# Spectral mixing in a two-layer Fourier kernel: one transfer per coefficient half-block, the input stationary in TensorE, products turned back by VectorE

## The edit

Block b now holds the frequencies 8q + b, so that one transfer covers all 128 partitions for each half, two a block in place of eight, all issued by SP. The ring has five slots (two of them in the buffer of layer 1's weights, which are loaded after the fifth block is mixed). In the mixing, x is the stationary side and 128 columns of coefficients stream past it, 16 products a block; VectorE turns the products of each block back (`turn_products`), one more instruction a block. GpSimd and ScalarE share the scaling of x. VectorE turns the coefficients of block 0 ahead of the means, those of block 1 ahead of x. The last channel is loaded in two halves, `take` works in three parts, and layer 1's input comes from a few wide products and a turn (`input1`) in place of many narrow ones.

```diff
 def freq(q, b):
-    return 4 * b + q
+    return 8 * q + b
+RING = [RING0, RING0 + 1, RING0 + 2, NS, NS + 1]
+HEAD = 5
-        def load_w0(eng, b, quads):
+        def load_w0(eng, b):
             for f, src in enumerate((coeff_re, coeff_im)):
-                for q in quads:
-                    eng.dma_start(view(xres, w0_at(b, f), [[1, K0 * C]], 32, 32 * q),
-                                  src[:, freq(q, b)].rearrange("r x c -> r (x c)")).then_inc(s_w0[b][f], 16)
+                tile, at = w0_part(b, f)
+                part = bass.AP(tensor=src.tensor, offset=src.offset + b * K0 * C,
+                               ap=[[8 * K0 * C, 4], [K0 * K0 * C, 32], [1, K0 * C]])
+                eng.dma_start(tile[:, at:at + K0 * C], part).then_inc(s_w0[b][f], 16)
...
-            load_w1(sp, (0, 1))
...
+            for b in range(HEAD):
+                load_w0(sp, b)
+            sp.wait_ge(s_sqd, NSQ_D)
+            sp.dma_start(junk_d[:, :], col_inv).then_inc(s_ci, 16)
+            for b in range(HEAD, NB):
+                sp.wait_ge(s_mix, b - len(RING) + 1)
+                load_w0(sp, b)
+            sp.wait_ge(s_mix, len(RING))
+            load_w1(sp, range(4))
...
-            def mix(b):
-                pe.wait_ge(s_xbd, 4 * (b + 1))
-                for f in range(2):
-                    pe.wait_ge(s_tr, 2 * b + f + 1)
-                    for kx in range(K0):
-                        j, at = kx % 4, 64 * (kx // 4) + 8 * b
-                        last = nc.tensor.matmul(ymix[b][32 * j:32 * j + 32, at:at + 8],
-                                                xres[:, w0_at(b, f) + C * kx:w0_at(b, f) + C * kx + C],
-                                                view(xbd, 512 * (b % 2) + 16 * kx + 1 - f, [[4, 4], [1, 2]]),
-                                                start=(b in (0, 4, 6) and f == 0 and kx < 4), stop=(f == 1), skip_group_check=True)
...
+            def mix(b, f):
+                if f == 0:
+                    pe.wait_ge(s_xbd, 4 * (b + 1))
+                    pe.wait_ge(s_xbdp, 4 * (b + 1))
+                    if b >= 4:
+                        pe.wait_ge(s_turned, b - 3)
+                pe.wait_ge(s_tr, 2 * b + f + 1)
+                tile, at = w0_part(b, f)
+                for s in range(2):
+                    for g in range(4):
+                        xs = 512 * (b % 2) + 256 * f + 64 * g + 32 * s
+                        last = nc.tensor.matmul(ymix[b % 4][32 * g:32 * g + 32, P * s:P * s + P], xbd[:, xs:xs + 32],
+                                                view(tile, at + C * (16 * s + g), [[4 * C, 4], [1, C]]),
+                                                start=(f == 0 and s == 0), stop=(f == 1), skip_group_check=True)
...
+            def added_input1():
+                pe.wait_ge(s_low1, 1)
+                nc.tensor.matmul(lin[:, 0:K1 * C], con("add1", 0, P, 64), csb[0:64, 0:K1 * C], start=False, stop=False,
+                                 skip_group_check=True)
+                nc.tensor.matmul(lin[:, 0:C], con("add1_first", 0, P, 64), csb[0:64, 0:C], start=False, stop=False,
+                                 skip_group_check=True)
+                nc.tensor.matmul(lin[:, 0:C], con("add1_swap", 0, P, 64), view(csb, 1, [[2, NP], [-1, 2]], 64),
+                                 start=False, stop=True, skip_group_check=True).then_inc(s_yl, 1)
...
@@ ScalarE @@
+            def scale_x(b):
+                for q in range(2):
+                    for f in range(2):
+                        act_in, act_out = xt_of(q, b, f), xbd_of(q, b, f)
+                        copy(act_out, act_in, sv[32 * q:32 * q + 32, 7:8]).then_inc(s_xbd, 1)
+            def products(b):
+                act.wait_ge(s_turned, b + 1)
+                at = 256 * (b % 2)
+                copy(view(ym, 8 * b, [[256, 2], [64, 4], [1, 8]]), view(turned, at, [[P, 2], [40, 4], [1, 8]]))\
+                    .then_inc(s_ym, 1)
...
@@ VectorE @@
+            def turn_products(b):
+                dve.wait_ge(s_mix, b + 1)
+                if b >= 2:
+                    dve.wait_ge(s_ym, 2 * (b - 1))
+                nc.vector.transpose(turned[:, 256 * (b % 2):256 * (b % 2) + 256], ymix[b % 4][:, 0:256])\
+                    .then_inc(s_turned, 1)
...
-            wide()
+            wide_squares()
+            turn_w0(0)
+            wide_means()
             variance()
+            turn_w0(1)
             spectra_by_channel()
             for b in range(NB):
-                turn_w0(b)
+                if b >= 2:
+                    turn_w0(b)
+                if b:
+                    turn_products(b - 1)
...
+            input1()
...
@@ GpSimd @@
             def scale_x(b):
-                for q in range(4):
-                    part = slice(32 * q, 32 * q + 32)
-                    nc.gpsimd.tensor_scalar(view(xbd, 512 * (b % 2) + 4 * q, [[16, K0], [1, 3]], 32, 32 * q),
-                                            view(xt, b, [[32, K0], [8, 3]], 32, 32 * q), sv[part, 7:8], None,
-                                            ALU.mult).then_inc(s_xbd, 1)
+                for q in range(2, 4):
+                    for f in range(2):
+                        nc.gpsimd.tensor_scalar(xbd_of(q, b, f), xt_of(q, b, f), sv[32 * q:32 * q + 32, 7:8], None,
+                                                ALU.mult).then_inc(s_xbdp, 1)
```

More of the change, by code:

```diff
@@ L32 @@
     "col_dft": NW * 2 * K0, "ident": P, "take_c0": P, "take_c1": P, "take_s0": P, "take_s1": P, "center": P,
-    "mean": 1, "share": 1, "block": 4, "block_neg": 4, "first_half": 1, "not_first": 1, "swap": C, "quarter": 32,
-    "pick": 2 * K0, "pick0": 2 * K0, "arr": 4 * 2 * K1, "arr0": 4 * 2 * K1, "pair_sum": P,
+    "mean": 1, "share": 1, "block": 4, "first_half": 1, "not_first": 1, "swap": C,
+    "pick": 2 * K0, "pick_dc": 1, "own1": P, "add1": P, "add1_first": P, "add1_swap": P, "pair_sum": P,
     "row_inv": 2 * H,
@@ L98, in constants, with spec_row, conv_row, to @@
         put("mean", z(i, COS, 0), 0, 1 / GROUP)
-    for m in range(K1):
[L100 to L107, removed]
+    def spec_row(ky, v):
+        return row_of(ky // 8, v, ky % 8)
+    def conv_row(ky, ri):
+        return 8 * (ky % 8) + 2 * (ky // 8) + ri
+    def to(arr, m, v):
+        return 32 * arr + 2 * m + v
+    for m in range(K1):
+        for v in range(2):
+            put("own1", spec_row(m, RE + v), to(0, m, v), 1)
+            put("add1", conv_row(m, v), to(0, m, v), 1)
+        put("own1", spec_row(m, NEG_IM), to(1, m, 0), 1)
+        put("add1", conv_row(m, 1), to(1, m, 0), -1)
+        put("own1", spec_row(m, RE), to(1, m, 1), 1)
+        put("add1", conv_row(m, 0), to(1, m, 1), 1)
+        re, im = (row_of(n // 8, HIGH, n % 8) for n in (2 * m, 2 * m + 1))
+        for row, arr, v, sign in ((re, 2, 0, 1), (im, 2, 1, 1), (im, 3, 0, -1), (re, 3, 1, 1)):
+            put("own1", row, to(arr, m, v), sign)
+        re, im = (conv_row(K1 - m, ri) for ri in range(2))
+        for row, arr, v, sign in ((re, 2, 0, 1), (im, 2, 1, -1), (im, 3, 0, 1), (re, 3, 1, 1)):
+            put("add1_first", row, to(arr, m, v), sign)
+    put("add1_first", 1, to(0, 0, 1), -1)
+    put("add1_first", 1, to(1, 0, 0), 1)
+    for arr in range(2):
+        put("add1_swap", 0, to(arr, 0, arr), -1)
     t[:, AT["share"]] = 1 / GROUP
     t[:, AT["block"]:AT["block"] + 4] = part[:, None] // 32 == np.arange(4)
-    t[:, AT["block_neg"]:AT["block_neg"] + 4] = -t[:, AT["block"]:AT["block"] + 4]
     t[:, AT["first_half"]] = np.where(part < 32, 0.5, 1)
@@ L151 @@
 HALF = NP // 2
+TAKES = [0, HALF, NP - 1, NP]
+NSQ_D = C + 2
 NY = 6
@@ L156, with transfers @@
 ORDER = [*range(FIRST_KEPT, C), *range(FIRST_KEPT)]
+RING = [RING0, RING0 + 1, RING0 + 2, NS, NS + 1]
+HEAD = 5
 def ring(b):
-    return RING0 + b % NR
+    return RING[b % len(RING)]
+def transfers(c):
+    return 0 if c == C - 1 else 1
 SLOT = [(c if c < NS else c - NS) for c in ORDER[:NKEPT]]
@@ L170, in loads_before @@
     slot = SLOT[q]
-    first = len([c for c in range(C) if slot < NS and c % NS == slot])
+    first = sum(transfers(c) for c in range(C) if slot < NS and c % NS == slot)
     return first + len([n for n in range(NKEPT, q) if SLOT[n] == slot])
@@ L210, in two_layers @@
         xt = turn
+        turned = junk_a
         spec = sb("spec", 1024)
@@ L262, in xbuf, with w0_part, xt_of, xbd_of @@
             return w1[:, (slot - NS) * W_WIDTH:(slot - NS + 1) * W_WIDTH]
-        def w0_at(b, f):
-            return ring(b) * W_WIDTH + 1024 * f
+        def w0_part(b, f):
+            tile, slot = (xres, ring(b)) if ring(b) < NS else (w1, ring(b) - NS)
+            return tile, W_WIDTH * slot + K0 * C * f
+        def xt_of(q, b, f):
+            return view(xt, 8 * (RE - f) + b, [[32, 4], [128, 8], [8, 2]], 32, 32 * q)
+        def xbd_of(q, b, f):
+            return view(xbd, 512 * (b % 2) + 256 * f + 2 * q, [[64, 4], [8, 8], [1, 2]], 32, 32 * q)
         s_soon = sem("s_soon")
@@ L270, in two_layers @@
```

(233 more changed lines are left out.)

136 lines of the change are left out of this document (51 added, 85 removed).

## What the kernel has to compute

```python
# layer 0: group norm (16 groups of 2 channels), then per mode (i, j) of the lowest 32 x 32
Wc = einsum('or,rijc->oijc', proj, coeff_real) + 1j * einsum('or,rijc->oijc', proj, coeff_imag)
x_ft = rfftn(gn(x))
out_modes = einsum('bcij,oijc->boij', x_ft[:, :, :32, :32], Wc)
x = x + irfftn(out_modes padded, s=(512, 512))
# layer 1: group norm again, 12 x 12 low and 12 x 12 high modes, weights w1 and w2, on the 512 x 512 spectra
# lo = einsum('bixy,ioxy->boxy', ...), hi likewise
x = x + irfft2(lo and hi padded)
# x (8, 32, 512, 512), coeff_* (32, 32, 32, 32), proj (32, 32), w* (32, 32, 12, 12)
```

## Where the time went without the edit

| | |
|---|---|
| profiled execution, and the span of its slowest core | 334.48 us, 332.7 us |
| spans of the eight cores | 324.4 to 332.7 us |
| busy PE, DVE, ACT, POOL | 72%, 50%, 26%, 7% |
| moved, and mean rate over the span | 94.65 MB, 284 GB/s |
| rate in the last 15 of 40 slices, the page's GB/s row | 217 (the last), the others 286 to 392 GB/s |
| DMA share and rate of core 2, 142 to 150 us | 0.53, 120 GB/s |
| the same, 158 to 166 us | 0.94, 250 GB/s |
| the same, 182 to 190 us | 0.01, 2 GB/s |
| granted TensorE clock, 135 to 190 us | 0.50 |

### Profiler output for the unedited kernel

The page is one execution under the profiler, slowest core; times in us unless marked ns, Lnnn a source line. Parts: engine busy times, 40 slices in busy tenths (PEclk is TensorE's granted clock), DMA queues, the critical chain, the costliest instruction groups (busy, mean ns, idle before and its releaser), DMA issues.

```text
span 332.7 us, 6109 instructions; the slowest of 8 cores (324.4 to 332.7 us)
## 1 busy us (share of the span) xinstructions
PE 238.9 (72%) x2554; PEld 134.7 (40%) x2554; DVE 166.9 (50%) x256; ACT 86.3 (26%) x172; POOL 23.4 (7%) x44
## 2 busy tenths in 40 slices
PE   0769997989988772643745899999999779994000
PEld 0224443436434262643644735555554445552000
DVE  0223523523532204835410149999999679997000
ACT  2246855545755321000000111121212021210000
POOL 2000000000000005344510000000000000000000
PEclk9979999999999787555555569999999979998555
DMA  7999999999999999548956079999999999999995
GB/s 216 320 343 336 346 342 336 353 338 347 339 324 289 197 212 192 149 110 214 255 170 217 4 252 226 286 293 348 328 331 334 330 392 345 346 352 350 349 357 217
DMA packets 15435, 94.65 MB, mean 284 GB/s; under 512 B 2480, under 2 KB 2608, under 8 KB 5552
## 3 DMA queue, kind: packets, MB, share of 16 engines
q1 hardware_dynamic: 8880, 55.33, 54.2%
q10 hardware_dynamic: 6528, 38.93, 35.7%
HBM read 60.70 MB, written 33.55 MB: 283 GB/s over the span
## 4 chain that ended last, share of the span: by engine, by line
DMA 25%; PE 22%; issue 19%; DVE 14%; SPq 10%; ACTq 1%; ACT 1%; DVEq 0%
DMA xres<-in_x_dram 21%; DVE xres L879 12%; SPq L363 10%; DMA xres<-n_L_conv_coeff_real_dram 4%; PE pa L500 4%; PE pb L602 3%; PE pa L413 3%; DVE gs L871 2%; PE m L580 1%; PE m L500 1%; PE t L616 1%; PE pb L560 1%; PE t L617 1%; PE pa L616 1%; PE m L616 1%
## 5 line engine op out<-in xcount | busy, mean ns | idle before, releaser
L413 PE MATMUL pa<-xres,const 128*64 128x512 f32 x256 | 66.7, 645 | 25.1 <-DMA xres<-in_x_dram 25.1
L800 DVE SCALAR_TENSOR_TENSOR junk_d<-xres 128x1024 bf16<-128x1024 f32 x32 | 39.2, 1225 | 73.5 <-DMA xres<-in_x_dram 72.9
L668 ACT ACTIVATE gs<-pb 128x512 fp32r<-128x512 f32 x32 | 19.4, 605 | 96.4 <-PE pa L617 27.1
L413 PEld LDWEIGHTS pa<-xres,const 128*64 128x64 f32 x256 | 17.8, 145 | 50.7 <-issue 50.5
L602 PE MATMUL pb<-spec,zall 112*32 112x512 f32 x256 | 37.4, 660 | 0.7 <-issue 0.7
L677 ACT ACTIVATE junk_a<-xres 128x1024 bf16<-128x1024 f32 x32 | 33.7, 1055 | 6.3 <-DMA xres<-in_x_dram 5.8
L836 DVE STREAM_TRANSPOSE xres<-xres 128x1024 f32<-128x1024 f32 x16 | 19.3, 1233 | 18.9 <-DMA xres<-n_L_conv_coeff_real_dram 14.8
L500 PE MATMUL pa<-xbd,xres 128*32 128x8 f32 x768 | 12.2, 202 | 21.2 <-issue 14.8
L879 DVE TENSOR_TENSOR xres<-t,xres 128x512 f32<-128x512 f32 x40 | 25.7, 684 | 1.5 <-PE t L617 1.3
L871 DVE TENSOR_TENSOR gs<-pb,gs 64x512 fp32r<-64x512 f32 x32 | 22.2, 694 | 7.8 <-ACT gs L668 6.9
L879 DVE TENSOR_TENSOR xres<-pa,xres 128x512 f32<-128x512 f32 x40 | 25.7, 684 | 0.3
(11 more groups left out here) (106 smaller groups left out, 199.3 us busy)
## 6 DMA issues: line engine op xcount, KB each, us to landing
xres<-in_x_dram SPq DMA_DIRECT2D x44, 1024.0 KB, 31.4
out_dram<-xres ACTq DMA_DIRECT2D x28, 1024.0 KB, 28.8
xres<-n_L_conv_coeff_real_dram SPq DMA_DIRECT2D x16, 128.0 KB, 4.0
xres<-n_L_conv_coeff_imag_dram SPq DMA_DIRECT2D x16, 128.0 KB, 5.5
xres<-n_L_conv_coeff_real_dram ACTq DMA_DIRECT2D x16, 128.0 KB, 5.5
xres<-n_L_conv_coeff_imag_dram ACTq DMA_DIRECT2D x16, 128.0 KB, 5.8
w<-in_x_dram SPq DMA_DIRECT2D x2, 1024.0 KB, 8.7
out_dram<-xres ACTq DMA_DIRECT2D x4, 512.0 KB, 4.3
```

The lines of the kernel that those rows point to most:

```text
L413: last = nc.tensor.matmul(fa[s % 2][64 * i:64 * i + 64, :], con("row_dft", 64 * j, 64), xres[:, at:at + W], start=(j == 0), stop=(j == NJ ...
L800: nc.vector.scalar_tensor_tensor(junk_d[:, :].bitcast(BF16), xs, 1.0, xs, ALU.mult, ALU.mult, accum_out=sq[:, NP * (2 + n) + s:NP * (2 + n ...
```

## Expected

The prediction took the middle stage to bound the kernel where the change acts, since the second pass waits for all of it. 334 us, less 18 from mixing ending sooner, plus 1.5 lost behind it, gave about 317 us, range 309 to 326.

## Timing with the edit

The edit cost 10.4% of the run time.

The changed kernel took 368.84 us (median of four runs) against 334.11 us for the kernel before on the same chip: a ratio of 1.104, 95% interval 1.099 to 1.110. The profiled execution's slowest core had a span of 366.8 us, and the eight cores lie between 363.5 and 366.8 us, so no single core is to blame. Ratios compare fast executions alone; of the kernel before, on the chip of the experiments, one of seven (342.04 us) is a slow one and stays out of them.

A forecast was written before the change was run, and what follows sets the result against it.

The forecast's parts named there:

- traffic bounds the second pass: Second pass: length set by traffic at over 280 GB/s, unchanged by the change, so the middle stage's gain reaches the end.
- five blocks are loaded ahead: Middle stage: with five blocks loaded ahead, VectorE sets the pace with 2.5 us plus some 0.5 us a block.
- mixing starts near 129 us: Start of mixing: set by x's turn (1.93 us) and shared scaling of about 2 us, 4 us sooner than before.
- a block takes about 3.2 us and 2 us come once: Mixing: 129 + 8 x 3.2 + 2 = 157 us at its end, 18 us sooner; own spectra and input add the 2.
- The products of a block were said to take TensorE 3.8 us before: Mixing on TensorE: 32 instructions of 128 columns a block take about 2 us, against 3.8 before.
- 1 to 2 us are lost between mixing and the first column product: After mixing, 21 us before: wide products save what the serial turn and copies add, within 1 to 2 us lost.
- the strongest way to the other side: Mixing handovers in series at 5.5 us a block, end chain 4 us longer: 338 us; slower by over 1% had 0.02.
- The chance of 0.94 for faster: Whole kernel: 0.94 for faster by over 1%, against 0.04 for within 1% and 0.02 for slower by over 1%.

The follow-up runs named there:

- the spread restored: The changed kernel with each coefficient half sent as four transfers of 32 rows in place of one, all on SP: 322.07 us, ratio 0.953 to the kernel before.

## Afterwards

### Why the prediction was wrong

The main cause: every coefficient transfer (512 KB, 128 rows of 4 KB, read as [4, 32, 1024]) used only four sixteenths of the DMA engines. While such transfers ran alone, the DMA share was 0.26 and the rate 105 GB/s, a half-block took 4.8 us, and all 16 halves at that pace take 16 x 4.8 = 77 us, an estimate. Mixing ended at 205.5 us in place of 175.3, and the kernel took 368.84 us in place of 334.11. With the same data sent as four transfers of 32 rows, and the rest of the change kept, the kernel took 322.07 us against 338.26 us of the kernel before on that chip (ratio 0.953). With one transfer whose source is 128 rows at one even step it took 321.23 us (its rows land on other partitions, so this run measures the loading alone); with two transfers of [2, 32, 1024] the DMA share was 0.13, the rate 52 GB/s and the time 448.1 us. And the kernel before, with its transfers joined to [4, 32, 1024] and issued by SP alone as the only edit, went from 338.26 to 370.84 us.

A rule for this stands in the Trainium skill, "DMA: Bandwidth & Descriptors", section "Why a DMA increments its semaphore by 16 and not by 1": the number of DMA engines k is the largest, up to 16, that divides the size of the slowest dimension (other than 1) on both sides. By it, [4, 32, 1024] on 128 partitions gets 4 engines and 32 or 128 rows get 16. The measured shares of 0.26 for 4, 0.13 for 2 and 0.91 for 32 (143 to 148 us) agree. Its section "Rules for kernel authors" adds that an outermost size under 16 confines the whole transfer to at most that many engines.

Step by step:

- That traffic bounds the second pass, and that what the middle stage gains or loses reaches the end: right. From the first column product to the end it took 136.2 us before, 136.7 us after and 136.3 us with the four transfers.
- That five blocks are loaded ahead, so that VectorE's turns set the pace: this is the step that failed. The sum had no term for the loading; it took the data to be there. Before, a half was four transfers of [32, 1024]; joining them kept bytes and rows but changed the outermost dimension from 32 to 4. When mixing began at 133.6 us, VectorE had turned four of the ten halves, and from then on it got one every 5 us, which it needed 1.25 us to turn. No row of the kernel before showed such a transfer, so a row of DMA durations could not have warned; the shape in the diff could.
- That mixing starts near 129 us: 133.6 us after, and 132.6 us with the spread restored. There the two turns of block 1 (2.4 us together) stood ahead of x's turn, which began only at 128.8 us (its own 1.2 us included, that makes 130.0), and GpSimd's part of the scaling took 2.3 us.
- That a block takes about 3.2 us and 2 us come once, so that mixing ends near 157 us: with the spread restored it ended at 157.2 us, but by two misses that cancelled. It started 3.6 us late, and from start to end it took 24.6 us, the once-only work included, where the forecast had 27.6. The sizes of the coefficient turns (1.2 us each), of TensorE's 32 instructions (1.9 us) and of the products' turn (0.45 us) were right. Two readings were not. The products of a block were said to take TensorE 3.8 us before; their 128 instructions took 2.1 us in the first block and 16.1 us in all eight, so this part hardly got shorter. And VectorE was not what the chain of waits ran through: between 132.6 and 157.2 us the chain of core 2 holds twelve of GpSimd's scalings (6.1 us) and no coefficient turn.
- That 1 to 2 us are lost between mixing and the first column product: with the spread restored 27.2 us passed in place of 21.2, so 6 us were lost. Layer 1's products stood still there twice, for 4.5 and 1.6 us, against once for 0.9 us before; the cause was not tested.
- That the strongest way to the other side is handovers in series at 5.5 us a block, with 338 us: it isn't what happened. Handovers ran at 3.1 us a block once the data was there.

So without the joined transfer the forecast comes close in total: 317 us against 334 is a ratio of 0.950, and 0.953 was measured. The steps don't support it that well. By them 18.1 us were gained up to the end of mixing and 6.0 lost behind it, 12 us in all, while the times on one chip differ by 16.2 us; the traces compared are from two chips, which differ by about 4 us in the kernel before (334.11 and 338.26 us). How the gain divides among the parts of the change was not tested. The chance of 0.94 for faster was far too high for a sum in which one new kind of transfer had no price.

In the changed kernel the last three halves were worse still: VectorE got them 8.2, 11.6 and 8.4 us apart, not 5. By then the loads of layer 1's weights, of the inverse table and of x had been issued behind them, and the DMA share was 0.92 (184 to 203 us). That the later loads slow the earlier ones on the four engines fits, but no run tested it.

### What to carry to other kernels

When small transfers are joined, look at the outermost dimension of both access patterns, not only at bytes, rows and the number of transfers: here [32, 1024] x 4 ran fast and [4, 32, 1024] at 105 GB/s. If the blocks can't be laid out with a large size outermost (32 and 128 were tried here), keep several transfers: four of 32 rows held SP for 1.8 us and lost next to nothing to the single one of 128 rows (322.07 us, and 321.23 us in one run). In a profile, a DMA share that sits flat at a simple fraction of 16 (0.26, 0.13) while somebody waits for a DMA is the sign. A transfer that holds its issuing queue for microseconds in place of 0.33 us is a second one only together with such a low share: with the DMA engines full (share 1.00), one of 128 rows that was spread well held SP for 8.46 us.

### What the runs showed of the hardware

The duration of an issue is no cost of describing: the same 128 rows of 4 KB held SP for 4.79 us with four outermost and for as little as 0.33 us with 128. A load that comes behind is held up too: after the changed kernel's last coefficient transfer, the first load of layer 1's weights, whose shape the diff left alone (576 KB), held SP for 4.76 us; with the four transfers it held SP for 0.42 us.

The rate did not grow as the DMA share did. With four outermost the share of 0.26 moved 105 GB/s; with 32 outermost a share of 0.91 moved 198 GB/s (143 to 148 us), not quite twice as much. In the kernel that reads 128 rows at one even step, the loads from 80 to 95 us, x and some coefficients, moved 333 GB/s at a share of 1.00. Why share and rate part was not tested.

The second pass kept its length under a lower clock. With the four transfers, core 2 had a granted clock of 0.80 (1.00 being 2.4 GHz) from 184 to 250 us, after 0.50 from 160 to 184 us, and TensorE was busy without a break; before, core 2 had 0.99 over the first 66 us of the pass, and TensorE was busy for 63.75 us of them. First before, then with the four transfers:

```profile
196.00:262.00 66.00, 63.75 (x324) 34.12 (x320) 61.83 (x98) 11.74 (x20) 0.00 (x0) 0.99 0.98 306
```

```profile
184.00:250.00 66.00, 66.00 (x295) 35.73 (x292) 59.15 (x91) 10.79 (x18) 0.00 (x0) 0.80 0.98 306
```

At the lower clock TensorE got through 295 instructions in this stretch in place of 324, yet the DMA share of 0.98 and the 306 GB/s are the same, and the pass took 136.3 us against 136.2. Over the whole pass TensorE was busy for 109.7 us with the lower clock and 100.6 us before, so in either case it had over 26 us to spare, and the transfers had almost none. Within one execution it is the same: with the four transfers, core 3 had a clock of 0.81 from 184 to 250 us and a span of 318.2 us, core 4 had 1.00 and 318.5 us.
